# A loop of two peeled, double-buffered chunks on TensorE becomes a loop of one chunk with one pair of product banks

### What is the reference?

```
def step(f, _):                                  # layer 1, ten times
    f = f * src_norm[:, None]
    agg = jax.ops.segment_sum(f[src], dst, num_segments=n)
    f = agg * dst_norm[:, None]
    f = (1.0 - ALPHA) * f + ALPHA * feat0
    return (f, None)
...
x = _layernorm(x + _L1_gnn_ref(x, src, dst), axis=-1)
x = _layernorm(x + segment_sum(x[src], dst), axis=-1)     # layer 2, once
```

### What does the change do?

The loop of a pass has one turn for each chunk, and nothing is peeled but the last turn-back. A turn is: wait until the former chunk's copy is done, product, and then (not in the first turn) the turn-back of the former chunk. Which half of `turned` and which `back` bank this uses depends on the parity of the turn; both variants stand in the code, each behind a branch on the parity. There is one pair of product banks. The drain is gone: the last matmuls of a product raise semaphores themselves (three of the last four raise `product_ready`, the very last one `a_used`), and ScalarE waits on both before it copies. Every product now has the waits on `parts_ready` that only a pass's first product had.

```
-        prod = [pb(f"p_prod{m}", [P, 2, 512], F32, q) for m in range(2)]
+        prod = pb("p_prod", [P, 2, 512], F32, q)
...
-                def product(n, m, source, p=None):
-
-                    pe.wait_ge(product_copied, n * 2 + (m + 1))
+                def product(t, source, p):
+
+                    pe.wait_ge(product_copied, t + 2)
                     for h in range(HG):
-                        if p is not None:
-                            await_alone(pe, k.passed_pe, parts_ready, p * HG + (h + 1))
-                        await_alone(pe, k.passed_pe, a_loaded[h], n * 32 + 16 * (m + 1))
+                        await_alone(pe, k.passed_pe, parts_ready, p * HG + (h + 1))
+                        await_alone(pe, k.passed_pe, a_loaded[h], t * 16 + 16)
...
+                                    if unit >= NB * 3 - 2 and (unit, w) != (NB * 3 - 1, 1):
+                                        mm.then_inc(product_ready, 1)
                         mm.then_inc(a_used, 1)
 
-                    pe.drain().then_inc(product_ready, 1)
-
-                def turn_back(n, d, m):
-
-                    pe.wait_ge(product_copied, n * 2 + (m + 3))
-                    pe.wait_ge(taken, n * 2 + (m + 1))
+                def turn_back(t, d, m):
+
+                    pe.wait_ge(product_copied, t + 3)
+                    pe.wait_ge(taken, t + 1)
...
                 def one_pass(p, source):
                     with pe.Fori(0, planes) as d:
-
-                        product(pe.snap(u, min_val=0, max_val=passes * DIGITS * NCH), 0, source, p)
-                        with pe.Fori(0, NCH // 2 - 1):
-                            n = pe.snap(u, min_val=0, max_val=passes * DIGITS * NCH)
-                            product(n, 1, source)
-                            turn_back(n, d, 0)
-                            product(n + 1, 0, source)
-                            turn_back(n, d, 1)
+                        with pe.Fori(0, NCH) as c:
+                            t = pe.snap(u, min_val=0, max_val=passes * DIGITS * NCH)
+                            product(t, source, p)
+                            odd = pe.snap(c % 2, min_val=0, max_val=1)
+                            with pe.If(c > 0):
+                                with pe.If(odd > 0):
+                                    turn_back(t - 1, d, 0)
+                                with pe.If(odd < 1):
+                                    turn_back(t - 1, d, 1)
                             pe.reg_add(u, u, 1)
-                        n = pe.snap(u, min_val=0, max_val=passes * DIGITS * NCH)
-                        product(n, 1, source)
-                        turn_back(n, d, 0)
-                        turn_back(n, d, 1)
-                        pe.reg_add(u, u, 1)
+                        turn_back(pe.snap(u, min_val=1, max_val=passes * DIGITS * NCH) - 1, d, 1)
...
-                        act.wait_ge(product_ready, n * 2 + (m + 1))
+                        await_alone(act, k.passed_act, product_ready, n * 6 + 3 * (m + 1))
+                        await_alone(act, k.passed_act, a_used, n * (2 * HG) + (m + 2) * HG)
                         act.wait_ge(summed, n * 2 + (m + 1))
```

More of the change, by code:

```diff
@@ L1151, in _ @@
                 planes = pe.value_load(k.ctl[0:1, 1:2], min_val=1, max_val=DIGITS)
-                u = pe.alloc_register("pairs_pe")
+                u = pe.alloc_register("chunks_pe")
                 pe.reg_mov(u, 0)
@@ L1170, in product @@
                                     rows = slice(strip * D, (strip + 1) * D)
-                                    mm = nc.tensor.matmul(view(prod[m][rows, w, :], 0, [[QW, 2], [1, QW]]),
+                                    mm = nc.tensor.matmul(view(prod[rows, w, :], 0, [[QW, 2], [1, QW]]),
                                                           source[:, h * HH + j, r * D:(r + 1) * D],
@@ L1221, in body @@
                     for m in range(2):
-                        act.wait_ge(product_ready, n * 2 + (m + 1))
+                        await_alone(act, k.passed_act, product_ready, n * 6 + 3 * (m + 1))
+                        await_alone(act, k.passed_act, a_used, n * (2 * HG) + (m + 2) * HG)
                         act.wait_ge(summed, n * 2 + (m + 1))
                         nc.scalar.copy(view(turned[:], m * CW, [[HW, 2], [1, HW]]),
-                                       view(prod[m][:], 0, [[512, 2], [1, HW]])).then_inc(product_copied, 1)
+                                       view(prod[:], 0, [[512, 2], [1, HW]])).then_inc(product_copied, 1)
                 with act.Fori(0, STEPS):
```

### What does the profiler show before the change?

One profiled execution on the slowest core, in us unless ns is written; L12 is line 12 of the kernel. 1 busy time (PEld: TensorE's weight loads), 2 busy tenths in 40 slices (PEclk: granted clock), 3 DMA queues, 4 the chain that ended last, 5 costly groups with the idle time before them and its releaser, 6 DMA issues. The chain is left out here.

```text
span 17096.5 us, 397550 instructions
## 1 busy us (share of the span) xinstructions
PE 14417.9 (84%) x141860; PEld 9526.3 (56%) x141861; DVE 8838.1 (52%) x13201; ACT 5006.3 (29%) x10225; POOL 7476.6 (44%) x8530
## 2 busy tenths in 40 slices
PE   3888888888888769999999999878888888888887
PEld 2667677667766535555555555544444444444444
DVE  6555555555555421111011110128888888888888
ACT  2333333333333200000000000004444444444444
POOL 4555555555555100000000000017777777777776
PEclk9877777777777669999999999989999999999999
DMA  2111111111111039998999999861111111111111
GB/s 85 45 44 43 42 45 43 44 43 45 43 44 43 29 142 345 341 343 337 340 342 339 341 341 342 316 223 30 31 31 31 31 31 31 31 30 31 31 31 29
DMA packets 1140415, 2191.40 MB, mean 128 GB/s; under 512 B 399083, under 2 KB 506087, under 8 KB 1138759
## 3 DMA queue, kind: packets, MB, share of 16 engines
q1 hardware_dynamic: 928851, 2062.78, 33.7%
q0 software_dynamic: 210496, 113.01, 4.6%
HBM read 2002.85 MB, written 172.28 MB: 127 GB/s over the span
## 5 line engine op out<-in xcount | busy, mean ns | idle before, releaser
L1413 POOL DMA_INDIRECT m_src<-x_after_layer,m_idx x3240 | 3105.1, 958 | 6785.4 <-DMA m_idx<-in_src 5668.7
L1171 PE MATMUL p_prod<-a_slot,f_parts 128*32 128x448 fp8e4 x90552 | 4474.7, 360 | 392.0 <-issue 343.6
L175 POOL DMA_INDIRECT l_xin<-in_x,l_idx x3240 | 3068.0, 947 | 2476.5 <-DMA l_idx<-in_src 1268.3
L1171 PEld LDWEIGHTS p_prod<-a_slot,f_parts 128*32 128x32 bf16 x90552 | 2566.6, 99 | 2247.1 <-issue 586.7
L1544 PE MATMUL radial_ps<-radial_w,radial_hidden 128*128 128x384 f32 x6480 | 2459.6, 512 | 401.2 <-DVE m_products L1683 209.1
L1549 PE MATMUL m_visit_ps<-m_products,m_onehot 128*128 128x288 f32 x8420 | 2349.9, 427 | 456.2 <-DVE m_products L1702 239.2
L1264 DVE TENSOR_TENSOR agg<-agg,p_back 128x224 f32 x154 | 59.7, 388 | 4463.0 <-PE p_back L1185 4463.0
L1549 PEld LDWEIGHTS m_visit_ps<-m_products,m_onehot 128*128 128x128 f32 x8420 | 1599.7, 193 | 1226.9 <-issue 640.5
L1544 PEld LDWEIGHTS radial_ps<-radial_w,radial_hidden 128*128 128x128 f32 x6480 | 1140.0, 191 | 1630.2 <-DVE m_products L1683 759.5
L616 PE MATMUL e_visit_ps<-e_onehot,e_hidden 128*97 x8420 | 1581.8, 368 | 541.2 <-issue 480.2
L750 DVE TENSOR_TENSOR hot_hi<-window_hi,number_ps 128x1568 bf16<-128x1568 f32 x784 | 1399.9, 1786 | 1175.2 <-PE degree_ps L577 1114.1
(11 more groups left out here) (197 smaller groups left out, 11894.1 us busy)
## 6 DMA issues: line engine op xcount, KB each, us to landing
a_slot<-multiplicity_digit SPq DMA_DIRECT2D x1078, 1568.0 KB, 9.3
multiplicity_digit<-a_image SPq DMA_DIRECT2D x392, 392.0 KB
edge_w<-in_edge_weight SPq DMA_DIRECT2D x324, 320.0 KB
l_xin<-in_x,l_idx POOLq DMA_INDIRECT x3240
m_src<-x_after_layer,m_idx POOLq DMA_INDIRECT x3240
xt<-in_edge_attr SPq DMA_DIRECT2D x324, 80.0 KB
edge_directions<-rel_unit SPq DMA_DIRECT2D x12, 675.0 KB, 3.8
m_unit<-edge_directions SPq DMA_DIRECT2D x324, 25.0 KB
```

What stands on the lines that cost most here:

```text
L175: pool.indirect_dma_start(k.xin[m][:, j, :], None, k.io["x"], bass.IndirectOffsetOnAxis(k.idx[m][:, j:j + 1], 0)).then_inc(k.gathered[m], 16)
L1171: mm = nc.tensor.matmul(view(prod[m][rows, w, :], 0, [[QW, 2], [1, QW]]), source[:, h * HH + j, r * D:(r + 1) * D], slots[h][:, 2 * w:2 * ...
L1413: pool.indirect_dma_start(src[m][:, j, :], None, k.x3_d, bass.IndirectOffsetOnAxis(idx[m][:, j:j + 1], 0)).then_inc(gathered[m], 16)
```

### How fast was the old version?

| | us |
|---|---|
| median of three runs | 17071.12 (17070.09 to 17088.16) |
| the profiled execution | 17098.35 |
| its span | 17096.5 |
| the stage of the change in it: first product to last addition | 6264 to 11411 |

### What happened to the run time?

New time over old: 0.9727, so faster.

The changed kernel takes 16617.73 us in the median of four runs, 460 less than the 17077.57 of the kernel before beside it: a ratio of 0.9727, with an interval from 0.9715 to 0.974. The forecast was 16,605. The profiled execution took 16613.71 us.

What follows compares the result with a forecast made beforehand. TensorE's idle holes at taken closing branches, waiting for code, were the bound, not DMA. Eleven passes 4,606, outer branches 29, cold starts 5: 4,640 against 5,105, 465 less; median 16,605 us, eight in ten 16,530 to 16,770.

Steps and rivals of the forecast that it cites:

- The closing branch: TensorE's branch ending each turn: 0.22 us, its code staying resident as in the loop on line 655, instead of 6.06.
- the 2 to 3 given as a sign: MB that TensorE's instruction queue would move in the stage if the forecast was right, against 13.47 before.
- the first page: Start of the loop's code, fetched anew on every old turn; the taken branch was said to wait for it.
- The forecast period of 29.77 us: Time per chunk in the new loop, set by product, ScalarE's copy and release, with 0.4 us of TensorE idle time.
- The lower bound: Least time per chunk, 29.33 us, if the copy were hidden: 27.65 for the product plus 1.68 for the turn-back.
- The pass: One of eleven in the stage: thirteen chunks of 29.77, a last of 31.1, 0.6 for late code, 418.7 us.
- The split of the 465 us: Stage saving divided into 396 from branches, 40 from shorter chunks, some 30 from code pages no longer late.
- The term of 396 us for the branches: Removing 55 taken closing branches inside passes, each costing 7.2 us: 4.9 of TensorE idle time plus 2.3 of slower product.
- the 40 us of the shorter chunks: Saving in the stage from chunks of 29.77 us instead of 30.12.
- Fetching on every turn: Every closing branch in the new loop waits for code: a pass 507 us, median near 17,575; chance 0.05.
- DMA: Engines holding only 370 GB/s, not 400, become the bound: a chunk takes 30.4 us, median 16,700; chance 0.08.
- The copy in the open: TensorE's sequencer does not run ahead across the new branches: period 31.2 us, median 16,810; chance 0.06.

Runs made afterwards that it cites:

- 220 split: Changed kernel with 220 of a product's 588 multiplies split into two of half the columns, some 1,710 instructions a turn: 17808.23 us, 1.0424 of the before.
- the half loads: Changed kernel loading only half of each adjacency-matrix slot, the other half zero, products and waits the same: 16628.52 us, 0.9733 of the before.
- the first run: Changed kernel with the drain put back at the end of each product, ScalarE released by the drain alone: 16754.08 us, 0.9802 of the before.

### Why was the prediction right, point by point?

*The closing branch.* Right: 0.206 us, where 0.22 was forecast from the edge loop, and q8 at 0.98 MB, less than the 2 to 3 given as a sign. But the argument was looser than it read. It placed the limit somewhere between the edge loop and the old turn, and took it for a matter of length alone; the runs show that from 1,585 to 1,710 instructions the place of the loop decides. The longest turn that stayed in every pass, 1,485, is 17 per cent longer than the changed one. At the prediction's 73 bytes each, the changed turn of 1,265 instructions is some 92 KB that is not fetched again. Beyond 1,485 the runs show no length that stays in every place: 1,585 were fetched on about every second turn in one of the three, 1,710 stayed in one, and 2,270 in none. What the prediction calls the first page is one packet of q8, 0.02 MB, in the first taken branch of the kernel before (6354.4 to 6360.8).

*The chunk.* The forecast period of 29.77 us was measured to the hundredth, partly by luck: 0.37 us to the copy where 0.30 stood, 0.49 from the copy to the multiply where 0.57 stood. (The 0.30 priced ScalarE's semaphore steps by a TensorE row, 0.051 us; in the changed kernel's trace ScalarE's own take 0.017.) The run with both waits on the copy shows that the chain it named does set the period. The lower bound was 0.27 too low, since a turn-back starts 27.92 us after its product's start and not 27.65, so the copy's chain is 0.17 us longer than TensorE's own work and not 0.44.

*The pass.* First chunk 30.52 us (6660.52 to 6691.04; 30.37 forecast), last 31.16 (6629.36 to 6660.52; 31.1), so a pass is 30.52 + 12 x 29.77 + 31.16 = 418.9, and 418.7 was forecast.

*The split of the 465 us.* Here a size was off. The term of 396 us for the branches is right for a loop with drains: summed over the 55 turns of the kernel before, the holes are 266 us of idle time and the products behind them 129 us longer than 27.99 (4.8 and 2.35 us each, where the sum has 4.9 and 2.3), together 395. Without a drain the same 55 holes cost 221 and 93, together 314, and the loop is worth 307. The drain's going stood in the sum only within the 40 us of the shorter chunks. It is worth 136 to 154, since a drain also keeps the sequencer from running ahead: across the closing branch in the old loop, across the parity branches in the new. With the drain kept, the new loop's chunk is 30.575 us in the mean where the old one's was 30.12: 0.455 us in each of 143 turns are 65 us for branches in the open, and 395 less 65 is about the 332 measured. The sum came out because both parts were removed together.

*The rivals.* Fetching on every turn did not happen, and its price was too low: with 220 split, a pass in which every turn waits takes 569 to 575 us where the rival had 507. DMA is refuted as a bound by the half loads. The copy in the open is refuted in the changed kernel; something close to it, branches in the open behind a drain, is what the first run shows.

### What carries over to other kernels?

In these runs a long loop on TensorE paid for its code: a turn of 1,485 instructions waited at no closing branch, one of 2,270 at every one, and the old loop lost 6 us at the branch, plus a slow start behind the hole (2.35 us), so halving the turn beat peeling and double buffering. Look at the closing branch's own row and at the instruction queue before choosing how far to unroll, pass by pass if the loop stands in the program more than once, for a median hides the copy that stays. Compare with another loop of the same kernel, and expect the loop's place in the program to matter near the limit, here from 1,585 to 1,710 instructions. The drain was dear here, 136 to 154 us, where branches follow it, because it takes away the run-ahead that hides them; semaphores on the last matmuls did its work without that.

### What was not expected of the hardware?

One loop of 1,585 instructions, standing in the program three times, stays resident in two places and is fetched on about every second turn in the other, with closing branches of 0.206 and 7.3 us in the median of a pass in the same execution; at 1,710 the same three places give a fetch on every turn, on about every second turn, and none. With the drain put back, idle times of 0.76 to 1.07 us in each turn are followed by a granted clock of 0.50 near the start of 17 products; without it no product behind a pass's first is slowed so. DMA engines with a share of 1.00 at 379 GB/s did not hold up a kernel that runs just as fast at a share of 0.60 and 190 GB/s. And a branch that falls through costs TensorE's sequencer 0.07 us and one that is taken to resident code 0.21 us, which shows in the time only where a drain has emptied the array ahead of it.
